# The triangle stage: residual added by GpSimd on sums kept 4096 times too large, the first image's normalisation on VectorE, four buffers at the end

## What was changed

The mix stage no longer divides its sums by 4096; x1 and x2 lie in DRAM at 4096 times their value, the epsilons of the two group norms that read them are scaled to match, and the LSTM stage divides when it adds its residual. So the triangle's residual sum is a plain addition of two tensors. For the first three images GpSimd does it, after its subtraction for a tile of the next image; VectorE takes the statistics two tiles late. In the first image the fp32 normalisation moves from ScalarE to VectorE. At the end, where the way out of the last image runs alone, loads and stores go through four slots instead of two (the extra ones are the tiles of the way in, no longer in use), and VectorE still adds.

```diff
+XS = SA * SW
+DESCALE = 1.0 / XS
 
...
                     nc.scalar.activation(rows.rearrange("c r (k w) -> c (r k) w", w=PER)[:, :, 4:8],
                                          acc[2 * k][:, :].rearrange("c (w m) -> c m w", w=4), ACT.Identity,
-                                         bias=bias[:, 0:1], scale=DESCALE).then_inc(out_done, 1)
+                                         bias=bias[:, 0:1]).then_inc(out_done, 1)
...
-            group_norm_coefficients(nc, n, stats1, coef, SA, first_loads)
+            group_norm_coefficients(nc, n, stats1, coef, SA, GN_EPS * XS * XS, first_loads)
...
+        ENDS = 4
+        spare = xh[:, 0:4 * PT * TILE].bitcast(F32)
+        end_xr = [xin[:, 0, :], xin[:, 1, :], xr[:, 0, :], xr[:, 1, :]]
+        end_xo = [xo[:, 0, :], xo[:, 1, :], spare[:, 0:PT * TILE], spare[:, PT * TILE:2 * PT * TILE]]
+        end_in = [n.sem(f"end_in{k}") for k in range(ENDS)]
+        end_stored = [n.sem(f"end_stored{k}") for k in range(ENDS)]
+
+        def end_tile(slots, m, u):
+            return halves_of(slots[m % ENDS])[:, :, u * TILE // 2:(u + 1) * TILE // 2]
...
+                def end_tiles(v, m):
+                    return dram_tiles(v, (B - 1) * NB + m // 2, m % 2)
+
+                def load_end(m):
+                    sp.dma_start(halves_of(end_xr[m % ENDS]), end_tiles(x1, m)).then_inc(end_in[m % ENDS], 16)
...
-                with sp.Fori(PAIRS // 2 - NB - 1, PAIRS // 2) as j:
-                    load_r(j, 0)
-                    store(j - 1, 1)
-                    load_r(j, 1)
-                    store(j, 0)
-                store(PAIRS // 2 - 1, 1)
+                BEFORE = PAIRS // 2 - NB - 1
+                load_r(BEFORE, 0)
+                store(BEFORE - 1, 1)
+                load_r(BEFORE, 1)
+                sp.wait_ge(hi_done, B * TILES)
+                sp.wait_ge(xn_done, B * TILES)
+                load_end(0)
+                load_end(1)
+                store(BEFORE, 0)
+                load_end(2)
+                store(BEFORE, 1)
+                load_end(3)
+                for m in range(NL):
+                    sp.wait_ge(x2_done, (B - 1) * TILES + (m + 1) * PT)
+                    sp.dma_start(end_tiles(x2, m), halves_of(end_xo[m % ENDS])).then_inc(end_stored[m % ENDS], 16)
+                    if m + ENDS < NL:
+                        load_end(m + ENDS)
...
-                with pool.Fori(0, B * NB) as i:
+                def rows(b, i, first, start):
                     for tt in range(2 * PT):
-
-                        pool.wait_ge(hi_done, i * (2 * PT) + (tt + 1))
-                        pool.wait_ge(xn_done, i * (2 * PT) + (tt + 1))
-                        j = i % NB
-                        nc.gpsimd.tensor_tensor(plane_tile(xl, j, tt), halves_of(xn[:, tt, :]),
-                                                plane_tile(xh, j, tt), ALU.subtract).then_inc(lo_done, 1)
-
-                def gated(i, tt):
-
-                    T = (B - 1) * TILES + (i * (2 * PT) + tt)
-                    k, u = divmod(tt, PT)
-                    pool.wait_ge(lifted, i * (2 * PT) + (tt + 1))
+                        T = b * TILES + (i * (2 * PT) + tt)
+                        pool.wait_ge(hi_done, T + 1)
+                        pool.wait_ge(xn_done, T + 1)
+                        nc.gpsimd.tensor_tensor(plane_tile(xl, i, tt), halves_of(xn[:, tt, :]),
+                                                plane_tile(xh, i, tt), ALU.subtract).then_inc(lo_done, 1)
+                        if not first:
+                            k, u = divmod(tt, PT)
+                            if u == 0:
+                                pool.wait_ge(r_in[k], (b - 1) * (16 * NB) + i * 16 + 16)
+                            pool.wait_ge(o_done, T - (TILES - 1))
+                            nc.gpsimd.tensor_tensor(slot_tile(xo, k, u), slot_tile(xo, k, u), slot_tile(xr, k, u),
+                                                    ALU.add).then_inc(x2_done, 1)
+
+                with pool.Fori(0, NB) as i:
+                    rows(0, i, True, False)
+                with pool.Fori(1, B) as b:
+                    with pool.Fori(0, NB) as i:
+                        rows(b, i, False, False)
+
+                def gated(m, u):
+
+                    tile = m * PT + u
+                    pool.wait_ge(lifted, tile + 1)
                     if u == 0:
-                        pool.wait_ge(stored[k], (B - 1) * (16 * NB) + i * 16 + 16)
-
-                    pool.wait_ge(st_done, T - 3)
-                    nc.gpsimd.tensor_tensor(slot_tile(xo, k, u), halves_of(xn[:, tt, :]), plane_tile(gate, i, tt),
-                                            ALU.mult).then_inc(o_done, 1)
-
-                with pool.Fori(0, NB) as i:
-                    for tt in range(2 * PT):
-                        gated(i, tt)
+                        if m < 2:
+                            pool.wait_ge(stored[m], (B - 1) * (16 * NB) + 16)
+                            pool.wait_ge(st_done, (B - 1) * TILES)
+                        elif m >= ENDS:
+                            pool.wait_ge(end_stored[m % ENDS], 16 * (m // ENDS))
+                            pool.wait_ge(st_done, (B - 1) * TILES + (m - ENDS + 1) * PT)
+                    nc.gpsimd.tensor_tensor(end_tile(end_xo, m, u), halves_of(xn[:, tile % (2 * PT), :]),
+                                            plane_tile(gate, m // 2, tile % (2 * PT)), ALU.mult).then_inc(o_done, 1)
+
+                for m in range(NL):
+                    for u in range(PT):
+                        gated(m, u)
...
-                        nc.scalar.activation(halves_of(xn[:, k * PT + u, :]), slot_tile(xin, k, u), ACT.Identity,
-                                             bias=shift, scale=scale).then_inc(xn_done, 1)
+                        if not own:
+                            nc.scalar.activation(halves_of(xn[:, k * PT + u, :]), slot_tile(xin, k, u), ACT.Identity,
+                                                 bias=shift, scale=scale).then_inc(xn_done, 1)
...
-                def add(b, i, tt):
+                def stat(b, i, tt):
 
                     T = b * TILES + (i * (2 * PT) + tt)
-                    k, u = divmod(tt, PT)
-                    if u == 0:
-                        dve.wait_ge(r_in[k], b * (16 * NB) + i * 16 + 16)
-                    dve.wait_ge(o_done, T + 1)
-                    nc.vector.scalar_tensor_tensor(slot_tile(xo, k, u), slot_tile(xo, k, u), DESCALE, slot_tile(xr, k, u),
-                                                   ALU.mult, ALU.add).then_inc(x2_done, 1)
-
-                def stat(b, i, tt):
-
-                    T = b * TILES + (i * (2 * PT) + tt)
-                    k, u = divmod((tt - 1) % (2 * PT), PT)
-                    dve.wait_ge(x2_done, T)
-                    nc.vector.bn_stats(st[:, bass.ds(T - 1, 1), :].rearrange("c a s -> c (a s)"),
+                    k, u = divmod((tt - 2) % (2 * PT), PT)
+                    dve.wait_ge(x2_done, T - 1)
+                    nc.vector.bn_stats(st[:, bass.ds(T - 2, 1), :].rearrange("c a s -> c (a s)"),
                                        slot_tile(xo, k, u)).then_inc(st_done, 1)
 
                 def leave(b, i, tt, start):
+                    if not start:
+                        dve.wait_ge(st_done, b * TILES + (i * (2 * PT) + (tt - 3)))
                     outer(b, i, tt)
-                    if not (start and tt == 0):
+                    if not (start and tt < 2):
                         stat(b, i, tt)
-                    add(b, i, tt)
...
+                def first_norm(i, k, start):
+
+                    if not start:
+                        dve.wait_ge(lo_done, i * (2 * PT) + (k - 1) * PT)
+                    dve.wait_ge(x_in[k], i * 16 + 16)
+                    for u in range(PT):
+                        nc.vector.tensor_scalar(halves_of(xn[:, k * PT + u, :]), slot_tile(xin, k, u), coef[:, 0, 0:1],
+                                                coef[:, 0, 1:2], ALU.mult, ALU.add).then_inc(xn_done, 1)
+
                 def batch(b, first=False):
                     def tiles(i, start):
 
+                        if first:
+                            first_norm(i, 0, start)
+                            first_norm(i, 1, start)
...
                     group(b, NGR - 1)
                     if not first:
                         stat(b - 1, NB, 0)
+                        stat(b - 1, NB, 1)
+                        dve.wait_ge(st_done, b * TILES)
...
-                for tt in range(2 * PT):
-                    add(B - 1, 0, tt)
-                    if tt:
-                        stat(B - 1, 0, tt)
-                with dve.Fori(1, NB) as i:
-                    for tt in range(2 * PT):
-                        add(B - 1, i, tt)
-                        stat(B - 1, i, tt)
-                stat(B - 1, NB, 0)
+                def end_add(m, u):
+
+                    if u == 0:
+                        dve.wait_ge(end_in[m % ENDS], 16 * (m // ENDS + 1))
```

(61 more changed lines are left out.)

## What the kernel has to compute

```python
def _L1_conv_ref(x, Wa1, ba1, Wa2, ba2, Wb1, bb1, Wb2, bb2, ln2_g, ln2_b, Wg, bg, Wz, bz):
    ...
    a = jax.nn.sigmoid((x @ Wa1 + ba1) * (x @ Wa2 + ba2))
    b = jax.nn.sigmoid((x @ Wb1 + bb1) * (x @ Wb2 + bb2))
    ...
    g = jax.nn.sigmoid(x @ Wg + bg)
    z = jnp.einsum('bikc,bkjc->bijc', a, b)
    return g * (_ln(z, ln2_g, ln2_b) @ Wz + bz)
...
x = x + _L0_conv_ref(_gn(x), ...)
x = x + _L1_conv_ref(_gn(x), ...)
x = x + _L2_conv_ref(_gn(x), ...)
x = x + _L3_conv_ref(_gn(x), ...)
```

## Baseline

| | |
|---|---|
| median of the runs | 2808.64 us (2806.25 to 2810.03) |
| the profiled execution's own time | 2800.7 us |
| its span in the trace | 2799.0 us |
| granted TensorE clock, mean | 0.935 |
| busy: TensorE, VectorE, ScalarE, GpSimd | 84%, 72%, 63%, 40% of the span |
| product of Wz times gate, in the three stretches that have both ways (first to last start) | 931.4 to 1252.9 us |
| the same product by GpSimd in the end, first start | 1283.6 us |
| residual addition, last start | 1350.3 us |

### Its profile

The page is one execution under the profiler, slowest core; times in us unless marked ns, Lnnn a source line. Parts: engine busy times, 40 slices in busy tenths (PEclk is TensorE's granted clock), DMA queues, the critical chain, the costliest instruction groups (busy, mean ns, idle before and its releaser), DMA issues. The chain is left out here.

```text
span 2799.0 us, 52066 instructions
## 1 busy us (share of the span) xinstructions
PE 2337.4 (84%) x17300; PEld 1698.6 (61%) x17300; DVE 2007.0 (72%) x3748; ACT 1763.4 (63%) x3213; POOL 1113.0 (40%) x1020
## 2 busy tenths in 40 slices
PE   4887877678736667675499999999998899999999
PEld 2444433233314445453388888888887688888887
DVE  7978878566641778887567777767776777777777
ACT  4888877556549767673377777777776333333333
POOL 4586765000014324244433333333331344444444
PEclk9999999899978888896699999999999899999999
DMA  8787745699953557574533333333331332332331
GB/s 293 228 244 221 237 129 143 231 381 384 373 165 102 196 180 260 180 265 145 174 136 135 119 120 121 135 135 135 135 135 74 135 116 102 112 116 103 112 115 56
DMA packets 286229, 481.25 MB, mean 172 GB/s; under 512 B 16435, under 2 KB 150083, under 8 KB 273859
## 3 DMA queue, kind: packets, MB, share of 16 engines
q1 hardware_dynamic: 152626, 412.72, 41.9%
q10 hardware_dynamic: 133520, 67.51, 8.3%
HBM read 292.34 MB, written 168.95 MB: 165 GB/s over the span
## 5 line engine op out<-in xcount | busy, mean ns | idle before, releaser
L1568 PE MATMUL lstm_z<-lstm_hs,lstm_wr 128*128 128x256 f32 x2048 | 484.6, 379 | 0.0
L1568 PEld LDWEIGHTS lstm_z<-lstm_hs,lstm_wr 128*128 128x128 f32 x2048 | 369.4, 190 | 42.5
L1723 POOL TENSOR_TENSOR lstm_xl<-lstm_xn,lstm_xh 128x512 f16<-128x512 f32 x128 | 176.4, 1379 | 452.0 <-ACT lstm_xh L1620 452.0
L1610 ACT ACTIVATE lstm_z<-lstm_z,lstm_bias 128x256 f32<-128x256 f32 x768 | 320.3, 443 | 24.1 <-PE lstm_z L1568 7.2
L1657 DVE TENSOR_TENSOR lstm_prod<-lstm_z,lstm_cell_gate 128x512 f32<-128x512 f32 x256 | 177.0, 691 | 213.5 <-ACT lstm_cell_gate L1610 213.5
L569 PE MATMUL dw_gate<-dw_xe,dw_v 128*64 128x512 f16 x768 | 210.6, 413 | 107.6 <-DVE dw_xo L742 45.7
L1562 PE MATMUL lstm_z<-lstm_xh,lstm_wh 128*128 128x256 f16 x1024 | 279.7, 273 | 13.2 <-POOL lstm_xl L1723 13.2
L1562 PE MATMUL lstm_z<-lstm_xl,lstm_wh 128*128 128x256 f16 x1024 | 279.7, 273 | 0.0
L1562 PE MATMUL lstm_z<-lstm_xh,lstm_wl 128*128 128x256 f16 x1024 | 279.7, 273 | 0.0
L1073 POOL TENSOR_TENSOR tri_xl<-tri_xn,tri_xh 128x512 f32 x128 | 158.7, 1240 | 271.4 <-ACT tri_xn L1215 271.2
L1883 ACT ACTIVATE rc_pair_hi<-rc_pair 128x256 f16<-128x256 f32 x128 | 53.3, 417 | 250.2 <-POOL rc_pair L1946 250.2
(11 more groups left out here) (287 smaller groups left out, 6822.2 us busy)
## 6 DMA issues: line engine op xcount, KB each, us to landing
dw_xq<-in_x_quads_dram SPq DMA_DIRECT2D x32, 1152.0 KB, 7.8
hf<-dw_bt ACTq DMA_DIRECT2D x64, 512.0 KB, 3.9
mix_hin<-hf SPq DMA_DIRECT2D x64, 512.0 KB, 5.8
mix_xin<-in_x_mix_dram SPq DMA_DIRECT2D x64, 512.0 KB, 6.9
tri_xin<-x SPq DMA_DIRECT2D x64, 512.0 KB, 3.5
tri_xr<-x SPq DMA_DIRECT2D x64, 512.0 KB, 4.3
x<-tri_xo SPq DMA_DIRECT2D x64, 512.0 KB, 3.2
lstm_xin<-x SPq DMA_DIRECT2D x32, 1024.0 KB, 8.8
```

The lines of the kernel that those rows point to most:

```text
L1568: return nc.tensor.matmul(z[q][r % 2][:, g * N:(g + 1) * N], wr[:, GATE_W[g], :], hs[:, q, :], start=False, stop=True, skip_group_check=True)
L1610: return nc.scalar.activation(out, z[q][s][:, g * N:(g + 1) * N], fn, bias=bc[:, GATE_W[g]:GATE_W[g] + 1], scale=DESCALE)
L1723: nc.gpsimd.tensor_tensor(xl[:, k, b, :], xn[:, b, :], xh[:, k, b, :], ALU.subtract).then_inc(xl_done, 1)
```

## Timing with the edit

New time over old: 1.0135, so slower.

The kernel took 2847.59 us (median of 4 runs, 2841.1 to 2850.05) against 2809.14 us before in the same comparison: a ratio of 1.0135, 95% interval 1.0116 to 1.0154. I had forecast 2771 us and faster. The profiled execution's span grew from 2799.0 to 2844.4 us.

A forecast was written before the change was run, and what follows sets the result against it. No saturated TensorE bounds the triangle stage: ScalarE limits the first image, VectorE the next three, where GpSimd would take over. Gains of 14 + 15 + 9 = 38 us gave 2771 us, range 2746 to 2801 (8 times in 10).

The forecast's parts named there:

- the sum for the three images: Triangle stage, three images: GpSimd becomes the limit at about 2.7 us a tile against 2.86, 15 us gained over 96 tiles.
- the waits for the residual and for VectorE's product: GpSimd, three images: these waits now stand ahead of the next subtraction, so little is won, 0.15 us a tile.
- The way it gave to the slower side: Three images: GpSimd's passes with waits need 3.3 us a tile, losing 42 us; kernel about 2828 us; slower had 0.10.
- The first image: Triangle stage, first image: ScalarE loses 805 ns of its 2.2 us a tile to VectorE; 14 us off 32 tiles.
- The limit that was to take over: First image: TensorE (about 1.7 us a tile) and the two-slot loads take over from ScalarE near 1.9 us.
- The end: Triangle stage's end: four buffers remove 12.1 us of load waits and 4.6 us behind GpSimd, additions stay slow; 9 us gained.
- the LSTM's changed addition: LSTM stage: its changed addition is off the path; no time was counted for it.

## Afterwards

### Why the prediction was wrong

**The main cause.** Moving the residual addition to GpSimd put it, with its waits, ahead of the next tile's subtraction (the step that makes the low part of TensorE's operand) in one engine's order. Whatever the addition waited for now held up the subtraction, and the subtraction feeds every engine that the addition waits for. The three stretches in which the way out of one image runs beside the way in of the next ("the three images") went from 351.2 to 422.8 us, +71.6 us, although no engine was busy for more than 26.74 us of a 40 us window. Two runs show it: with the same passes on GpSimd but the subtraction for the next tile ahead of the addition, those images took 337.5 us and the kernel 2760.05 us against 2847.59; with the addition back on VectorE, the statistics one tile behind it and all else kept, they took 354.5 us and the kernel 2779.39 us.

**The step that failed** was the sum for the three images: GpSimd's two passes, 1244 ns each, are 2.49 us, with gaps 2.7 us for a tile of 512 positions, against 2.86 before, so 15 us gained. As a price of work it was right: the passes measured 1157 and 1268 ns, and with the subtraction ahead GpSimd ran at 2.67 us a tile and the three images gained 13.7 us on the kernel before. But it was taken as the period, and the kernel as changed ran at 3.48 us a tile with GpSimd busy 26.74 of 40 us. The prediction did say that the waits for the residual and for VectorE's product now stand ahead of the next subtraction, and put them at 0.2 us a tile with the gaps. It did not follow the chain on: from the subtraction over TensorE's gate product, the projection and the product with Wz, over VectorE's product with the gate, to the addition and the next subtraction. Once around took 7.20 us for two tiles. The way it gave to the slower side (3.3 us a tile with waits, 2828 us; a slower kernel had a chance of 0.10) named the right place and was still too short.

**The first image** was right in direction and near in size: forecast 14 us less (its own step from 2.4 to 1.9 us a tile gives 16), measured 16.9 (104.3 to 87.4 us). Moving the fp32 normalisation from ScalarE to VectorE relieved the busiest engine, and VectorE, busy 26.85 of 40 us afterwards, had the room. The limit that was to take over is not what the trace shows: the prediction named TensorE and the loads near 1.9 us a tile, but ScalarE remained the busiest, 37.11 of 40 us against TensorE's 33.99, at 1.74 us a tile (23 subtractions in 40 us).

**The end** (the way out of the last image alone, now with four buffers) was right in kind: forecast 9 us less, measured 13.1 (69.6 to 56.5 us). The waits for loads went, as forecast, and VectorE's additions stayed slow, 1117 to 1221 ns in the mean against 1163 before. What it did not name is GpSimd's product, which ran just as free of gaps at 1654 and 1712 ns, against 1391 before.

**The rest** was right: the LSTM's changed addition cost nothing to be seen; from the end of the triangle stage to the end of the kernel the two traces differ by 0.3 us. With the addition on VectorE again and the sums still 4096 times too large, the three images took 354.5 us against 351.2, so the scaled sums cost little there.

**Cutting other links.** With TensorE's product with Wz one tile earlier the three images took 407.0 us, with VectorE's steps for a and b one tile later 403.0 us (in that run's fastest execution), with both 402.1 us. Each gave back 16 to 20 of 71.6 us, and both together 21: other waits took over. With both, GpSimd still stood idle for 154.2 us ahead of its additions, 81.3 us of it until VectorE's product and 72.8 us until the residual's load. My theory that one ring, then that two rings cost the time fell there. What the rings share is the subtraction behind the addition, and reversing that alone gave everything back and more, 85.3 us. How the remainder divides over the rings stays open; the load's part is read from code and waits, not from a run of its own.

### What to carry to other kernels

Before moving an operation to an engine with room, write down that engine's new order and follow it round: what does the moved operation wait for, and does that come, by way of the other engines, from what now stands behind it? If so, the period is the length of the ring divided by the tiles in it, not the busiest engine's work, and low busy time everywhere with waits in a ring is how the profile shows it. Put the step that feeds the others ahead of the one that waits for them; one tile of lead here was worth 85 us in the three images, where the change's other two parts gained 16.9 and 13.1 us.

### What the runs showed of the hardware

An fp32 pass of 128x512 on GpSimd and an fp32 addition of two SBUF tensors on VectorE slowed each other. In the end of the kernel after, where only the way out of the last image runs, GpSimd's products took 1711 and 1712 ns and VectorE's additions 1146 ns in the median; the fastest of each, 1269 and 669 ns, were the first product and the last addition, with no such pass on the other engine. In the three images GpSimd's subtraction took 1157 ns in the mean, and 1265 ns with the residual addition back on VectorE. Beside the product with the gate (747 ns, one input in PSUM) and the statistics (683 ns) GpSimd's addition stayed between 1253 and 1276 ns. The Trainium skill, SBUF — State Buffer, section "SBUF: two separate sides", says that GpSimd and a VectorE operation with two SBUF inputs share a port pair that one of them holds for its whole instruction; the trace agrees for these pairs. It does not show the durations adding up in full: 1269 and 669 would make 1938 ns, but a product took 1712 ns and a whole tile, one pass on either engine, 1.69 us. VectorE's fp32 normalisation of the first image, which reads one SBUF tensor, took 533 ns at its fastest and 1370 ns where it started just behind a subtraction on GpSimd (847.33 and 847.09 us); that the one slowed the other is likely, but was not tried by itself.
